# Sums of the last stage kept in PSUM, folds over four pairs, and a new order of all programs

## What was changed

In the last stage, `half_s` and `other_parts` write their sums into one of three PSUM banks, and `times_gate` reads that bank and writes the group's place in SBUF, where x is added. Groups lie two to a slot of `xo`, all sixteen at once, and x in ten places instead of eight. The folds go over four, four, two, two, two and two pairs instead of eight times two, so that `reduce` runs six times. The last group is made in three pieces of 256, 128 and 128 columns instead of two of 256. The order of calls is new on every engine; below, those of TensorE from the channel sums on, and of VectorE's last stage.

```diff
-    XRING, RESTRING, FRING, GRING, ... = 10, 5, 8, 12, ...
+    FRING = 2 * RESTRING
+    SRING = 3
+    FOLDS = [4, 4, 2, 2, 2, 2]
+    LAST = ((0, 256), (256, 128), (384, 128))
...
+        def y_tile(f):
+            return 2 * (OWN + 3) + f // 2
+        def s_bank(f):
+            return (tp[tp_index(OWN, 0) % TPBANKS], tp[(tp_index(OWN, 0) + 2) % TPBANKS], red)[f % SRING]
...
-            def fold(r):
-                for n, (ready, count) in enumerate(((s_e, 2 * r + 2), (s_dsq, 2 * r + 2))):
-                    pool.wait_ge(ready, count)
-                    first, second = own_cols(4 * r + n), own_cols(4 * r + 2 + n)
+            def fold(r, j):
+                p = pairs_before[r] + j
+                for n, ready in enumerate((s_e, s_dsq)):
+                    pool.wait_ge(ready, p + 1)
+                    if j > 1:
+                        pool.wait_ge(s_fold, fold_count(r, j - 1, n))
+                    first, second = own_cols(2 * p - 2 + n), own_cols(2 * p + n)
                     q.tensor_tensor(second, second, first, ALU.add).then_inc(s_fold, 1)
...
 def half_s(f):
-                parts = entries(final(f)[2])
-                for n, y in enumerate(entries(final(f)[1])):
-                    v.scalar_tensor_tensor(out=y, in0=y, scalar=hq[...], in1=parts[n], ...)
+                parts = entries(s_bank(f)[:, :])
+                for n, y in enumerate(entries(y_place(f))):
+                    v.scalar_tensor_tensor(out=parts[n], in0=y, scalar=hq[...], in1=parts[n], ...)
 def times_gate(f, half=None):
-                y = final(f)[1][:, cols]
-                v.scalar_tensor_tensor(out=y, in0=y, scalar=2.0 / XS, in1=g[:, f % GRING, cols], ...)
+                v.scalar_tensor_tensor(out=y_place(f)[:, cols], in0=s_bank(f)[:, cols], scalar=2.0 / XS,
+                                       in1=g[:, f % GRING, cols], ...)
 def other_parts(f):
+                if f >= SRING:
+                    act.wait_ge(s_m, f - SRING + 1)
...
 TensorE
             base(7, 0, 4)
+            reduce(1)
+            base(8, 0, 2)
+            base(8, 2, 16)
             total(5)
             base(7, 4, 16)
+            reduce(2)
             lora(7)
...
-            reduce(7)
             base(11, 0, 2)
-            dots()
             base(11, 2, 8)
-            total(7)
+            total(6)
             base(11, 8, 16)
             lora(11)
+            reduce(3)
+            reduce(4)
+            reduce(5)
+            total(7)
+            dots()
             base(12, 0, 16)
+            base(13, 0, 16)
             lora(12)
-            base(13, 0, 16)
+            base(14, 0, 16)
             lora(13)
-            base(14, 0, 16)
             lora(14)
             base(15, 0, 16, half=0)
             lora(15, half=0)
             base(15, 0, 16, half=1)
             lora(15, half=1)
+            base(15, 0, 16, half=2)
+            lora(15, half=2)
...
 VectorE, the last calls
             half_s(13)
             half_s(14)
             add_x(8)
             times_gate(12)
             times_gate(13)
             add_x(13)
+            half_s(15)
             times_gate(14)
             add_x(14)
             times_gate(15, 0)
             times_gate(15, 1)
             add_x(15, 0)
             add_x(15, 1)
+            times_gate(15, 2)
+            add_x(15, 2)
```

More of the change, by code:

```diff
@@ L194, in build @@
         s_ov = sem("s_ov")
-        s_st = [sem(f"s_st{k}") for k in range(FRING)]
+        s_st = [sem(f"s_st{k}") for k in range(8)]
         def own_cols(t):
@@ L227, in piece, with y_place, xt_tile, xt_place @@
             return slice(h * size, (h + 1) * size)
[L229 to L233, removed]
+        def y_tile(f):
+            return 2 * (OWN + 3) + f // 2
+        def y_place(f):
+            half = f % 2 * CH
+            return own_cols(y_tile(f))[:, half:half + CH]
+        def xt_tile(f):
+            return TILES - RESTRING + f % FRING // 2
+        def xt_place(f):
+            half = f % 2 * CH
+            return rest_cols(xt_tile(f))[:, half:half + CH]
+        def s_bank(f):
+            return (tp[tp_index(OWN, 0) % TPBANKS], tp[(tp_index(OWN, 0) + 2) % TPBANKS], red)[f % SRING]
         def entries(v):
@@ L244, in z_bank @@
         def z_bank(f, half=None):
-            return z[f % ZBANKS] if f < GROUPS - 1 or half != 1 else tp[(tp_index(OWN, 0) + 1) % TPBANKS]
+            return z[(f + 1) % ZBANKS] if half == 2 else tp[(tp_index(OWN, 0) + 1) % TPBANKS] if f == GROUPS - 1 and half == 1 else z[f % ZBANKS]
         def half_cols(half):
-            return slice(0, CH) if half is None else slice(half * CH // 2, (half + 1) * CH // 2)
+            return slice(0, CH) if half is None else slice(LAST[half][0], sum(LAST[half]))
         def tokens(tb):
@@ L262, in rstd_count, with fold_count, wait_own_free @@
             return t + 1 if t < OWN else OWN + (t // 2 - OWN_PAIRS) + 1
+        group_of = [r for r, pairs in enumerate(FOLDS) for _ in range(pairs)]
+        pairs_before = [sum(FOLDS[:r]) for r in range(len(FOLDS))]
+        folds_before = [sum(2 * (pairs - 1) for pairs in FOLDS[:r]) for r in range(len(FOLDS))]
+        def fold_count(r, j, n):
+            return folds_before[r] + 2 * (j - 1) + n + 1
+        def wait_own_free(engine, t):
+            r = group_of[t // 2]
+            j = t // 2 - pairs_before[r]
+            if j < FOLDS[r] - 1:
+                engine.wait_ge(s_fold, fold_count(r, j + 1, t % 2))
+            else:
+                engine.wait_ge(s_red, r + 1)
         block = ctx.enter_context(nc.Block())
@@ L270, in load_own @@
                 if before >= 0:
[L271 to L274, removed]
+                    wait_own_free(sp, before)
                     if before < OWN:
@@ L306, in load_vectors, with added @@
                 sp.dma_start(br[:, :], b_router.rearrange("(a e) -> a e", a=1).to_broadcast([P, E])).then_inc(s_vec, 16)
+            def added(engine, f, half=None):
+                if f in pool_adds:
+                    engine.wait_ge(s_o, pool_adds.index(f) + 1)
+                else:
+                    engine.wait_ge(s_ov, f - len([k for k in pool_adds if k < f]) + 1 + (half or 0))
             def load_xt(f):
@@ L341, in _ @@
+            load_own(5)
             load_w(2, 1)
-            load_b(1)
[L343 to L356, removed]
+            load_own(7)
+            load_rest(6)
+            load_rest(5)
@@ L357, in _ @@
+            load_rest(7)
+            load_w(3, 0)
+            load_own(9)
+            load_w(4, 0)
+            load_rest(8)
+            load_own(8)
+            load_w(3, 1)
+            load_b(1)
             load_rest(9)
             load_own(10)
+            load_rest(10)
             load_own(11)
+            load_rest(11)
             load_own(12)
+            load_rest(13)
             load_own(13)
-            load_w(4, 0)
             load_w(4, 1)
-            load_rest(10)
-            load_rest(11)
@@ L394, in _ @@
             load_rest(26)
             load_rest(27)
+            load_w(5, 1)
+            load_rest(25)
+            load_own(25)
+            load_own(24)
+            load_rest(24)
             load_own(26)
             load_own(27)
+            load_rest(28)
+            load_own(30)
+            load_own(29)
             load_own(28)
-            load_own(29)
-            load_rest(28)
             load_rest(29)
             load_rest(30)
-            load_own(30)
             load_own(31)
@@ L406, in _ @@
             load_w(6, 0)
+            load_xt(1)
             load_w(6, 1)
             load_w(7, 0)
-            load_w(7, 1)
[L410 to L413, removed]
+            load_xt(5)
+            load_xt(3)
+            load_xt(0)
+            load_xt(9)
+            load_xt(2)
+            load_xt(7)
+            load_w(7, 1)
+            load_xt(10)
+            load_xt(12)
+            load_xt(6)
+            load_xt(4)
+            load_xt(8)
+            load_xt(11)
+            store(1)
+            load_xt(13)
             store(0)
-            store(1)
-            load_xt(4)
+            store(4)
+            store(7)
             store(2)
+            store(10)
             store(3)
[L419 to L430, removed]
+            store(8)
             load_xt(14)
[L432 to L435, removed]
+            store(12)
             store(11)
             load_xt(15)
-            store(12)
+            store(6)
+            store(14)
+            store(5)
             store(13)
-            store(14)
+            store(9)
             store(15, 0)
             store(15, 1)
-            for k in range(FRING):
-                sp.wait_ge(s_st[k], 16 * (len(range(k, GROUPS, FRING)) + (k == (GROUPS - 1) % FRING)))
+            store(15, 2)
+            for k in range(8):
+                sp.wait_ge(s_st[k], 16 * (len(range(k, GROUPS, 8)) + (k == (GROUPS - 1) % 8) * (len(LAST) - 1)))
         @block.gpsimd
@@ L523, in add_x @@
```

(125 more changed lines are left out.)

305 lines of the change are left out of this document (139 added, 166 removed).

## The computation

```python
xn = _layernorm(x, axis=-1)
# s: for each position l, q = xn[:, :, l] (2 x c)
scores = jnp.einsum('lnc,lmc->lnm', q, q) / c ** 0.5
prob = jax.nn.softmax(scores, axis=-1)
s = xn + jnp.einsum('lnm,lmc->lnc', prob, q)
# g
base_out = jnp.einsum('bsd,od->bso', xn, W_base) + b_base
weights = sparsemax(jnp.einsum('bsd,ed->bse', xn, W_router) + b_router)
h = jnp.einsum('bsd,edr->bser', xn, lora_A)
expert_out = jnp.einsum('bser,bse,ero->bso', h, weights, lora_B)
out = x + s * silu(base_out + expert_out)
```

## Baseline

| what | value |
|---|---|
| time, median of three runs | 261.46 us (261.02 to 263.02) |
| the profiled execution: its span on the slowest core | 260.3 us (the eight cores: 254.7 to 260.3) |
| busy: TensorE, VectorE, ScalarE, GpSimd | 239.1, 225.6, 169.1, 137.5 us |
| TensorE's longest wait (L1373, for the first tile's statistics) | 10.7 us |
| TensorE busy from 20 to 50 us | 27.3 of 30 us |
| TensorE busy from 120 to 140, from 180 to 200 us | 19.2, 18.4 of 20 us |
| VectorE L954, reads one operand from PSUM | 32 instructions of 128x512, mean 670 ns |
| granted TensorE clock, mean of the slowest core | 0.997 |
| first matmul of 128x512 to the next, in the stretch from 124 us on | 0.216 us |

### Its profile

The page is one execution under the profiler, slowest core; times in us unless marked ns, Lnnn a source line. Parts: engine busy times, 40 slices in busy tenths (PEclk is TensorE's granted clock), DMA queues, the critical chain, the costliest instruction groups (busy, mean ns, idle before and its releaser), DMA issues.

```text
span 260.3 us, 4518 instructions; the slowest of 8 cores (254.7 to 260.3 us)
## 1 busy us (share of the span) xinstructions
PE 239.1 (92%) x1567; PEld 140.5 (54%) x1567; DVE 225.6 (87%) x380; ACT 169.1 (65%) x290; POOL 137.5 (53%) x227
## 2 busy tenths in 40 slices
PE   0397979999999999998999999999997999999992
PEld 0276978887997554442444443443342444444682
DVE  0689999999899996899889979998757799999996
ACT  1027559697946999679698988539477795311430
POOL 2230036269400762198773298857838697752960
PEclk9999999999999999999999999999999999999998
DMA  5999899996958889996997797999601313576143
GB/s 85 302 249 342 263 217 336 306 262 166 245 140 195 167 168 189 254 329 154 194 233 238 208 287 223 204 226 275 277 0 42 122 40 119 158 249 216 68 161 123
DMA packets 17303, 52.28 MB, mean 201 GB/s; under 512 B 2176, under 2 KB 2688, under 8 KB 17280
## 3 DMA queue, kind: packets, MB, share of 16 engines
q1 hardware_dynamic: 17280, 51.99, 72.4%
HBM read 47.78 MB, written 4.19 MB: 200 GB/s over the span
## 4 chain that ended last, share of the span: by engine, by line
DVE 34%; PE 20%; DMA 18%; issue 9%; ACT 8%; POOL 4%; DVEq 4%; SPq 2%; ACTq 0%; POOLq 0%
DMA xo<-x_nat 18%; DVE xo L1050 10%; DVE bn L877 6%; PE hb L1288 4%; DVE w_lo L944 4%; PE tp L1268 4%; DVE xo L1041 3%; PE z L1392 3%; DVE xo L1039 3%; PE z L1393 3%; PE z L1394 3%; PE hb L1290 2%; ACT junk L640 2%; DVEq L879 2%; DVE xo L1058 2%
## 5 line engine op out<-in xcount | busy, mean ns | idle before, releaser
L1392 PE MATMUL z<-yt_hi,w_hi 128*128 128x512 f16 (+2 forms) x304 | 101.9, 340 | 1.5 <-DVE yt_lo L954 1.2
L1394 PE MATMUL z<-yt_hi,w_lo 128*128 128x512 f16 (+2 forms) x304 | 101.9, 340 | 0.0
L1393 PE MATMUL z<-yt_lo,w_hi 128*128 128x512 f16 (+2 forms) x304 | 101.9, 340 | 0.0
L506 POOL TENSOR_TENSOR xo<-xo 128x1024 f32<-128x1024 f32 x16 | 39.3, 2473 | 29.3 <-DVE xo L1034 17.4
L1392 PEld LDWEIGHTS z<-yt_hi,w_hi 128*128 128x128 f16 x304 | 30.1, 99 | 30.8 <-issue 5.7
L877 DVE BATCH_NORM_STATS2 bn<-xo 128x6 f32<-128x512 f32 x50 | 31.6, 674 | 13.7 <-DMA xo<-x_nat 13.7
L1394 PEld LDWEIGHTS z<-yt_hi,w_lo 128*128 128x128 f16 x304 | 29.7, 98 | 25.4
L1393 PEld LDWEIGHTS z<-yt_lo,w_hi 128*128 128x128 f16 x304 | 29.7, 98 | 23.6
L476 POOL TENSOR_SCALAR ve<-mv 128x2 f32<-128x2 f32 (+1 forms) x20 | 6.2, 311 | 58.0 <-DVE mv L880 45.5
L649 ACT ACTIVATE yt_hi<-tp 128x512 f16<-128x512 f32 x32 | 17.7, 592 | 24.8 <-PE tp L1268 24.7
L877 DVE BATCH_NORM_STATS2 bn<-xr 128x6 f32<-128x512 f32 x50 | 31.8, 678 | 0.0
(11 more groups left out here) (145 smaller groups left out, 399.3 us busy)
## 6 DMA issues: line engine op xcount, KB each, us to landing
xo<-x_nat SPq DMA_DIRECT2D x32, 512.0 KB, 10.0
xr<-x_nat SPq DMA_DIRECT2D x32, 512.0 KB, 10.6
w_raw<-w_t SPq DMA_DIRECT2D x16, 512.0 KB, 14.7
xr<-x_t SPq DMA_DIRECT2D x16, 256.0 KB, 4.4
out_t<-xo SPq DMA_DIRECT2D x15, 256.0 KB, 3.0
g<-a_t SPq DMA_DIRECT2D x2, 512.0 KB, 12.2
b_pre<-lora_b SPq DMA_DIRECT2D x1, 320.0 KB, 8.3
out_t<-xo SPq DMA_DIRECT2D x2, 128.0 KB, 1.9
```

What stands on the lines that cost most here:

```text
L506: q.tensor_tensor(second, second, first, ALU.add).then_inc(s_fold, 1)
L1392: mm(out, w_hi[:, w, ks], yt_hi[:, k, cols], start=(k == 0 and (start == 0 or f == GROUPS - 1)), stop=False)
L1393: mm(out, w_hi[:, w, ks], yt_lo[:, k, cols], start=False, stop=False)
L1394: mm(out, w_lo[:, w, ks], yt_hi[:, k, cols], start=False, stop=False)
```

## Expected

TensorE was taken to bound the kernel from about 120 us on. Channel sums, their idle and another gap gave 261.5 - 2.8 - 1.8 - 0.8 = 256.1, rounded up for new waits to 256.5 us; range 252.5 to 260.5.

## Measured

The kernel now needs 1.9% more time.

| | before | changed |
|---|---|---|
| time, median of five runs | 261.46 us (lowest 260.96) | 268.85 us (lowest 265.76) |
| ratio to the kernel before | 1 | 1.0189, interval 1.0133 to 1.0246 |
| profiled execution, slowest core | 260.3 us | 267.1 us |
| the eight cores | 254.7 to 260.3 us | 257.4 to 267.1 us |
| mean granted TensorE clock of the cores | 0.995 to 1.000 | 0.978 to 0.993 |

The account below looks back on a forecast made before the run.

Parts of the forecast that it names:

- Channel sums: On TensorE: two of eight sums dropped saves 2.8 us busy, and running them late most of 2.2 us idle, counted 1.8.
- The gap between 180 and 200 us: TensorE's other gap there, 1.6 us by the table, may shrink by half, about 0.8 us.
- the 1.8 us: Saving on TensorE from running the channel sums late, when their folds are long done; most of 2.2 us idle.
- The last group in three pieces: End of TensorE's work: two pieces of 128 columns cost about 0.5 us more weight loads, tail about as much shorter.
- The last stage on VectorE: Sums through PSUM hardly stretched: about 1.6 to 2 us a group, ready by 247 us, hidden behind TensorE.
- The rival with 272 us: VectorE's last stage stays stretched at 3.42 us a group, ends near 270; kernel about 272 us; slower overall given 0.09.
- The reordered start can give or take 1 to 2 us; I count 0: New order of calls at the kernel's start: 1 to 2 us either way, entered in the sum as 0.
- The stage starts about 4 us later, near 209: VectorE's last stage, from 205.4 us: dots behind 9 us of group 11's matmuls, less 5 us saved.

## Review

### Why the prediction was wrong

**The main cause.** The change made the kernel 1.9% slower mainly because, in the new order, GpSimd's first fold ran at the same time as VectorE's mixing of the experts, and VectorE's small instructions with two operands in SBUF stood still until the fold's instruction had ended: a scan took 1.83 us instead of 0.23, four multiplies 3.04 instead of 0.90, the whole mixing 8.4 instead of 4.6 us. TensorE had a gap of 3.0 us behind it, then ran at half clock (granted 0.66 from 75 to 80 us). With nothing but one wait added, which holds the fold until the mixing is done, the gap shrank to 0.93 to 0.95 us and the clock from 75 to 80 us was 1.00 on all eight cores, and the ratio to the kernel before fell from 1.0189 (1.0133 to 1.0246) to 1.0031 (0.9986 to 1.0077): about 4 of the 5 us that the change had cost (0.0158 of 261.5 us).

**Channel sums: right, and more than was said.** Two sums fewer and no wait for folds were put at 2.8 + 1.8 us. Their busy time fell from 11.3 to 6.3 us and their idle from 2.2 us to none.

**The gap between 180 and 200 us: counted twice.** It was to shrink by 0.8 us on top. But 1.3 of its 1.6 us are the wait of the last channel sum for its fold, which the 1.8 us held already:

```profile
198.68 1.05 PE L1355 MATMUL red<-xo,ones 128*32 128x512 f32 x4 [1.27 <-POOL xo L506]
```

**The last group in three pieces: both sizes off, by little.** The two pieces of 128 columns were to cost 0.5 us and to shorten the tail by as much. They took TensorE 5.7 us instead of 5.6, and from its last matmul to the end the slowest core needed 5.2 us (261.9 to 267.1) instead of 4.7.

**The last stage on VectorE: right.** It was said that a group would take 1.6 to 2 us, as an operand in PSUM would not be stretched. It takes 0.87 + 0.69 us beside a busy GpSimd, where it had taken 1.89 + 1.53. The rival with 272 us, which needed the stretching to stay, did not come about; that the measured 268.85 us lies near it has another cause.

**"The reordered start can give or take 1 to 2 us; I count 0": this step failed.** The step put the new order of the start at nothing without laying the engines' lists beside each other, and it cost TensorE several times the 2 us that it allowed for. On all eight cores TensorE did less in the first 100 us: busy 79.6 to 83.2 us after, 84.8 to 87.1 before, at a granted clock of 0.95 to 0.98 instead of 1.00. With 3.0 us of gap, two shorter waits for scale factors (1.5 and 1.1 us, before 0.4 us and none) and 3.6 us of half clock this is 8 to 9 us on the slowest core. The half clock is summed from rows: sixteen pairs of matmuls of `hidden(0)`, the first tile times the experts' A, took 4.5 us instead of 2.8, and the work behind the gap about 1.9 us more than at full speed (twelve matmuls of 256 columns 0.214 us apart instead of 0.11, and two sets of transposes). About 4 us of it are the collision above: 2.1 us of gap (3.0 us, and 0.9 with the fold held back) and 1.9 us of half clock behind it. What the half clock of the start costs stays open: with the fillers of the start put back on top of the wait the time stayed where it was (1.0048 against 1.0031), but the clock from 20 to 40 us came back only in part (mean of the eight cores 0.93 against 0.89). VectorE has little room behind it, so that a faster TensorE may have had to wait there (argued, not tried): it is busy 9.6 to 9.7 of every 10 us between 40 and 60 us in either kernel. Work of TensorE put into the gap of 3.0 us showed that such a gap is VectorE's: as fast as fillers that compute nothing (278.9 us both, the changed kernel 282.2 us, the kernel before 273.1 us, all at a time of a lower granted clock), the gap spread over the next transposes.

**What the step had left unread.** The prediction used the rows on the stretching of VectorE beside GpSimd for the last stage only, where the change takes the collision away. The same collision is possible wherever GpSimd's work lands, and the new order moved the first fold from 58 us to 66.5 us, onto the mixing. Laying GpSimd's and VectorE's lists of both programs beside each other at that place would have raised the question.

**"The stage starts about 4 us later, near 209": mis-sized.** It started at 225.4 us, 19 us later than the 205.96 us of before (read as 205.4), and TensorE's last matmul ended at 261.9 us, not near 251. The dots ran at 215.4 us instead of 201.0, and the softmax weights behind them took 6.6 us (217.8 to 224.4) instead of 3.1, stretched by `put_together` on GpSimd, which before had waited for these weights from the third group on. This part is not the main cause's: with the first fold held back these weights took as long. TensorE lost up to 1.4 us on the weights of the last two groups. It also lost 4.2 and 4.1 us on scale factors whose squares ScalarE had late, on the two cores of 267.1 and 266.5 us, and at most 0.8 us on the other six. That these 4 us are what sets the two slowest cores apart is argued from the traces and was not tried alone.

**What stays open.** With the main cause away, the kernel is level with the one before and not 2% under it, though 5 us of channel sums are saved. Its trace shows where they may have gone, on its slowest core: waits of 1.5 and 0.9 us for scale factors and of 2.3 us for weights still being loaded at the start, a gap of 0.9 us still behind the mixing, 1.4 us for the last weights, the half clock at 20 to 40 us (granted 0.83), and tiles of x that land up to 1.6 us after VectorE is ready for them at the end. Of these only the fillers of the start were tried. The old order is no way out: with the new data flow in the old order TensorE waited 10.9 us for a gate, as the loads stood still behind a tile that the longer fold frees later (285.5 us beside 273.4 for the kernel before, both at a lower granted clock).

### What to carry to other kernels

Before moving a GpSimd instruction, lay VectorE's list beside the new place: a 2.4 us elementwise instruction there can stop a VectorE instruction with two SBUF operands for its whole length, however small that is (0.23 us became 1.83), and a chain of small ones on which TensorE waits passes the delay on. A gap on TensorE that moves when work is put into it belongs to the engine that releases it, and fillers show what part of its cost is clock, if the granted clock is read to see that they kept it. A sum accumulated over more pairs frees its buffers in another order; ask of each load which event it now waits for.

### What the runs showed of the hardware

The collision does not look like a sharing of bandwidth, which would slow a small instruction by a small time. VectorE's instruction ends when GpSimd's does, whatever its own size: the scan (alone 0.23 us) within 0.07 us of the fold's end, the scaling of 32 columns (alone 0.25 us) after 2.33 us, within 0.06 us of the fold beside it. With one operand in PSUM nothing of this is seen: two `half_s` took 0.87 us beside GpSimd, while `add_x` with both operands in SBUF was still stretched, from 0.69 to 1.68 us. Two SBUF operands are not the only case: among the softmax weights a TENSOR_SCALAR of 128x16 with one tensor as input took 1.03 us beside `put_together`, and 0.18 us before.

The Trainium skill describes this in "SBUF — State Buffer", section "SBUF: two separate sides": the two engines share a pair of ports as an exclusive lock, which the one that starts first holds for its whole instruction, and on VectorE's side it takes an instruction with two SBUF inputs (or in a 2-port mode) to be held, against a GpSimd instruction that reads SBUF. The trace agrees that the held instruction waits for the other's end (the scan, within 0.07 us) and that one operand in PSUM keeps it free (0.87 us beside GpSimd); whether the TENSOR_SCALAR ran in a 2-port mode no run here shows.

The fall of TensorE's clock was not foreseen at all. Behind a gap of 3.0 us the granted clock was 0.66 over the next 5 us, that is in part at the lower of its two levels (1.2 GHz), and matmuls of 256 columns stood 0.214 us apart instead of 0.11. Matmuls that compute nothing, put into the gaps, made that kernel 3.3 us faster (282.2 to 278.9 us, at a time of a lower granted clock).
